# A fused graph layer: products of the key sums behind a step's sums, four mixing groups ahead of the first sums, block 1 of x loaded and normalised first, a reload without one of its waits

**Trace summary.** One profiled execution on the slowest core, in us unless ns is written; L12 is line 12 of the kernel. 1 busy time (PEld: TensorE's weight loads), 2 busy tenths in 40 slices (PEclk: granted clock), 3 DMA queues, 4 the chain that ended last, 5 costly groups with the idle time before them and its releaser, 6 DMA issues.

```text
span 1186.5 us, 12944 instructions
## 1 busy us (share of the span) xinstructions
PE 1075.7 (91%) x3580; PEld 620.9 (52%) x3580; DVE 744.7 (63%) x1164; ACT 618.0 (52%) x2204; POOL 563.0 (47%) x587
## 2 busy tenths in 40 slices
PE   6898489999999999998989998969999988999995
PEld 4787245555565565554645454536556645444442
DVE  7642779888988989887877775877535521122211
ACT  2445688897988988787787697233000000111110
POOL 0277777777777777777676640040000041222210
PEclk9899789999989999999799899989999999999998
DMA  9667445545544444447774546733333122322221
GB/s 217 214 221 247 140 133 151 153 133 154 153 134 133 116 135 134 136 134 249 245 249 142 151 121 201 235 126 131 97 116 120 37 70 71 105 84 88 85 82 44
DMA packets 77424, 168.58 MB, mean 142 GB/s; under 512 B 23220, under 2 KB 39804, under 8 KB 77355
## 3 DMA queue, kind: packets, MB, share of 16 engines
q0 software_dynamic: 40448, 87.71, 26.6%
q1 hardware_dynamic: 36349, 79.53, 20.4%
q10 hardware_dynamic: 558, 0.52, 0.1%
HBM read 134.89 MB, written 34.32 MB: 143 GB/s over the span
## 4 chain that ended last, share of the span: by engine, by line
PE 72%; DVE 10%; POOL 6%; issue 4%; ACT 3%; DMA 3%; DVEq 0%; ACTq 0%; SPq 0%; POOLq 0%
PE ps L1373 42%; PE ps L1487 23%; POOL arena L499 6%; PE ps L1589 2%; DMA XR<-xr_tab,nidx 2%; DVE arena L1036 1%; DVE arena L1037 1%; DVE sc L1038 1%; ACT arena L675 1%; PE ps L1621 1%; PE ps L1576 1%; DMA arena<-o_d 1%; PE ps L1393 1%; PE ps L1381 1%; DVE arena L1056 1%
## 5 line engine op out<-in xcount | busy, mean ns | idle before, releaser
L499 POOL DMA_INDIRECT arena<-xl_tab,TAB x420 | 397.1, 945 | 145.8 <-issue 123.1
L1487 PE MATMUL ps<-WT,blk 128*125 128x512 f32 x960 | 424.3, 597 | 1.2 <-ACT WT L599 1.2
L1487 PEld LDWEIGHTS ps<-WT,blk 128*125 128x125 f32 x960 | 180.1, 190 | 211.8 <-issue 208.8
L675 ACT ACTIVATE arena<-arena,sc 128x64 f32<-128x64 f32 x1056 | 256.7, 333 | 1.4
L1373 PE MATMUL ps<-WT,blk 128*125 (+3 forms) x632 | 249.5, 551 | 8.3 <-DVE arena L1271 3.3
L1373 PEld LDWEIGHTS ps<-WT,blk 128*125 128x125 f32 x632 | 115.6, 190 | 129.2 <-issue 121.5
L1373 PE MATMUL ps<-arena,ident 128*128 128x256 f32 x498 | 129.0, 413 | 31.9 <-DVE arena L1059 16.6
L675 ACT ACTIVATE ps<-arena,sc 128x64 f32<-128x64 f32 x624 | 151.2, 297 | 0.0
L1373 PEld LDWEIGHTS ps<-arena,ident 128*128 128x128 f32 x498 | 102.9, 209 | 66.5 <-issue 34.3
L1036 DVE TENSOR_TENSOR arena<-arena,ps 128x2560 f32<-128x2560 f32 x42 | 118.5, 2821 | 1.4
L1037 DVE SCALAR_TENSOR_TENSOR arena<-arena,ps 128x2560 f32<-128x2560 f32 x42 | 118.5, 2820 | 1.4
(11 more groups left out here) (299 smaller groups left out, 1066.7 us busy)
## 6 DMA issues: line engine op xcount, KB each, us to landing
blk<-xnT_d SPq DMA_DIRECT2D x20, 500.0 KB, 6.8
WT<-in_L_ffn_w_dram SPq DMA_DIRECT2D x4, 2048.0 KB, 17.1
arena<-xl_tab,TAB POOLq DMA_INDIRECT x420, 2.8
o_d<-oo SPq DMA_DIRECT2D x40, 128.0 KB, 2.1
xnT_d<-WT SPq DMA_DIRECT2D x5, 1000.0 KB
q_d<-wraw SPq DMA_DIRECT2D x10, 500.0 KB
arena<-q_d SPq DMA_DIRECT2D x10, 500.0 KB
arena<-in_x_dram SPq DMA_DIRECT2D x10, 500.0 KB
```

The costliest lines, as they stand in the source:

```text
L499: g.indirect_dma_start(XL[:, r, j, :], None, xl_tab[:, :], bass.IndirectOffsetOnAxis(TAB[:, q, j:j + 1], 0)).then_inc(xl_here[r], 16)
L675: last = a.mul(to, m, sc[:, r, j, h:h + 1])
L1487: last = mm(ps[n % 3][0:PR, :], XB[i % 2][:, c, :], wt[:, w, c, half], start=c == 0, stop=c == KD - 1)
```

**Old kernel.**

| what | value |
|---|---|
| median of 3 runs | 1185.92 us |
| profiled execution, its own time | 1188.29 us |
| its span in the trace | 1186.5 us |
| TensorE (PE) busy | 1075.7 us, 91% |
| VectorE (DVE) busy | 744.7 us, 63% |
| ScalarE (ACT) busy | 618.0 us, 52% |
| GpSimd (POOL) busy | 563.0 us, 47% |
| mean granted TensorE clock | 0.959 |
| PE share of the chain that ended last | 72% |
| mixing matmuls (960) | 424.3 us |
| gathers of xl rows (420) | 397.1 us |

**Computes.**

```python
xn = _layernorm(x)
# graph branch
g = rmsnorm(xn) * rms_w @ W_down                # [1250, 256]
xl, xr = g @ Wl, g @ Wr                         # 4 heads of 64
e = einsum(leaky_relu(xl[src] + xr[dst], 0.2), att)
p = exp(e - segment_max(e, dst)[dst])
out = segment_sum(p * xl[src], dst) / segment_sum(p, dst)
gnn = out @ W_up
# mixing branch
Q, K, V = _l2norm(xn @ W_q.T), _l2norm(xn @ W_k.T), xn @ W_v.T
mix = Q * (sum(K * V, axis=rows) / n)           # the sum over all rows is the "key sum"
x = x + gnn + mix
x = x + ffn(_layernorm(x))                      # shared expert + top-1 of two
```

**Patch.**

- `mix_groups`: step 0 takes groups 0 to 3; the other 56 are spread over the 40 remaining steps. TensorE issues all four of step 0 ahead of the first `sum_messages`; ScalarE evacuates groups 0 and 1 ahead of its first weighting, VectorE groups 2 and 3 behind its first message.
- `wide_sums` (the products that spread the key sums over all rows) stand behind the mixing groups and sums of their step, 3 steps apart in place of 2, and VectorE's copies of them likewise.
- Block 1 of x is loaded ahead of W_down, Wl, Wr and att, and its statistics and factors are taken ahead of W_down's scaling and the search; the folding of Wl and Wr with att comes behind the search's first steps; the first hidden block is split in two halves around one product of the search.
- The read-back of the chunk sums no longer waits for the gathers of the last chunk.

```diff
--- before.py
+++ after.py
@@ -36,6 +36,7 @@
 RING = 4
 MIX_STEPS = QC - 1
 GROUPS = 6 * T
+FIRST = 4
 SORTED = T + 1
 PAD = 1 << 14
 TABS = 7
@@ -287,7 +288,10 @@
         def mix_groups(u):
-            return range(GROUPS * u // MIX_STEPS, GROUPS * (u + 1) // MIX_STEPS) if u < MIX_STEPS else ()
+            if u == 0:
+                return range(0, FIRST)
+            spread = lambda v: FIRST + (GROUPS - FIRST) * v // (MIX_STEPS - 1)
+            return range(spread(u - 1), spread(u)) if u < MIX_STEPS else ()
         in_psum = lambda q: PS_FROM <= q < QC - 2
         sum_bank = lambda q: 5 if PS_FROM - 1 <= q < QC - 1 else 5 + q % 2
@@ -338,11 +342,11 @@
                 sp.dma_start(W_BUFS[i], W[r * 128:r * 128 + 128, :]).then_inc(w_ld[i % 4], 16)
             load_rows_of_x(0)
+            load_rows_of_x(1)
             sp.dma_start(wd, W_down.rearrange("(k p) h -> p k h", p=128)).then_inc(ld_wd, 16)
             sp.dma_start(wl, Wl.rearrange("(k p) h -> p k h", p=128)).then_inc(ld_wd, 16)
             sp.dma_start(wr, Wr.rearrange("(k p) h -> p k h", p=128)).then_inc(ld_wd, 16)
             sp.dma_start(att8[:, :], att.rearrange("h d -> (h d)").partition_broadcast(128)).then_inc(ld_wd, 16)
-            load_rows_of_x(1)
             load_rows_of_x(2)
             sp.wait_ge(tab_ready, 1)
             sp.dma_start(edge_tab.rearrange("(p b) w -> p b w", p=PR), tab_sb).then_inc(tab_stored, 16)
@@ -429,7 +433,6 @@
                     sp.dma_start(to, w).then_inc(ff_w if u < 2 * MIX_STEPS // 3 + 3 else w2_here, 16)
             for i in range(2):
                 sp.wait_ge(o_stored[i], 1 + 16 * (QC // 2 - 1))
-            sp.wait_ge(xl_here[(QC + 1) % RING], 16 * (G + 1) * ((QC - 1) // RING + 1))
             for i in range(3):
                 load_sums(i)
             sp.wait_ge(kq_act, 4 * T)
@@ -706,6 +709,8 @@
                     last = a.activation(nk[:, t:t + 1], ssk[:, t, 0:1], ACT.Sqrt, bias=ssk[:, t, 1:2])
                 last.then_inc(nk_act, 1)
+            key(0)
+            key(1)
             weigh(0, 0)
             weigh(1, 1)
             for u in range(QC - 2):
@@ -715,7 +720,7 @@
                 for n in mix_groups(u):
                     if n >= 4 * T:
                         query(n)
-                    elif n % 4 < 2:
+                    elif n % 4 < 2 and u:
                         key(n)
                 if u < 2 * KD:
                     r, h = u // 2, u % 2
@@ -920,16 +925,36 @@
             at.add(v.tensor_copy(rmsw[:, :], ps[3][:, 0:KD]))
             row_stats(0)
             row_factors(0)
+            row_stats(1)
             dve.wait_ge(search_pe, 2)
             for i in range(RK):
                 c = slice(512 * i, min(512 * i + 512, N))
                 last = TT(less[:, c], ps[5 + i][0:PR, 0:c.stop - c.start], nrow[0:PR, c], ALU.is_lt)
             last.then_inc(search_dve, 1)
             at.wait()
+            row_factors(1)
             dve.wait_ge(ld_wd, 64)
             for k in range(KD):
                 last = TS(wd[:, k, :], wd[:, k, :], rmsw[:, k:k + 1], None, ALU.mult)
             last.then_inc(wd_ready, 1)
+            dve.wait_ge(search_pe, 3)
+            v.memset(ix[:, 2, T:], float(E))
+            v.tensor_copy(ix[:, 2, 0:T], ps[3][0:PR, 0:T]).then_inc(search_dve, 1)
+            dve.wait_ge(search_dve, 2)
...
+            TT(ix[:, 7, 0:T], ix[:, 5, 0:T], ix[:, 6, 0:T], ALU.mult).then_inc(search_dve, 1)
             TS(att2[:, :], att8[:, :], NEG_SLOPE, None, ALU.mult)
             at.link(TS(att8[:, :], att8[:, :], 1.0 - NEG_SLOPE, None, ALU.mult))
             for i, w in enumerate((wl, wr)):
@@ -937,26 +962,6 @@
                 last = RED(wlin[:, :, H * i:H * i + H], heads_view(tmpX), AXX, ALU.add)
                 at.link(last)
             dve.sem_inc(wlin_ready)
-            dve.wait_ge(search_pe, 3)
-            v.memset(ix[:, 2, T:], float(E))
-            v.tensor_copy(ix[:, 2, 0:T], ps[3][0:PR, 0:T]).then_inc(search_dve, 1)
-            dve.wait_ge(search_dve, 2)
...
-            TT(ix[:, 7, 0:T], ix[:, 5, 0:T], ix[:, 6, 0:T], ALU.mult).then_inc(search_dve, 1)
-            row_stats(1)
-            row_factors(1)
             at.link(TT(ix[:, 8, 0:T], ix[:, 4, 0:T], ix[:, 5, 0:T], ALU.add))
             dve.wait_ge(search_pe, 5)
             at.add(v.memset(ix[:, 9, 0:T], 0.0))
@@ -1143,6 +1148,8 @@
             score(0, 0, 1)
             score(1, 1, 1)
             message(0, 0)
+            for n in range(2, FIRST):
+                key_value(n)
             for u in range(QC):
                 if u + 2 < QC:
                     score(u + 2, u + 2, (u + 2) // RING + 1)
@@ -1166,11 +1173,11 @@
                 if u in NORM_STEPS:
                     key_scales(NORM_STEPS.index(u))
                 for h in range(2):
-                    if u == NORM_STEPS[-1] + 7 + 2 * h:
+                    if u == NORM_STEPS[-1] + 7 + 3 * h:
                         dve.wait_ge(g_wide, h + 1)
                         v.tensor_copy(gbc[:, 512 * h:512 * h + 512], ps[3][0:PR, :]).then_inc(g_dve, 1)
                 for n in mix_groups(u):
-                    if n < 4 * T and n % 4 >= 2:
+                    if n < 4 * T and n % 4 >= 2 and u:
                         key_value(n)
             dve.wait_ge(kq_act, 4 * T)
             TT(rq[:, :], ssq[:, :, 0], ssq[:, :, 1], ALU.add).then_inc(ssq_sum, 1)
@@ -1393,13 +1400,15 @@
                         last = nc.tensor.transpose(ps[(4 * b + j) % 3][:, c * PR:c * PR + PR], wraw[0:PR, j // 2, at_c:at_c + 128], ident[0:PR, 0:PR])
                     last.then_inc(xT_pe, 1)
-            def hidden(b):
-                pe.wait_ge(xT_act, 4 * b + 4)
-                pe.wait_ge(hT_act, b)
-                for h in range(2):
+            def hidden(b, halves=range(2)):
+                if halves[0] == 0:
+                    pe.wait_ge(xT_act, 4 * b + 4)
+                    pe.wait_ge(hT_act, b)
+                for h in halves:
                     last = chain(ps[4][:, h * BR:h * BR + BR].rearrange("p (t r) -> p t r", t=2),
                                  [(wd[:, k, h * 128:h * 128 + 128], xnT[b][:, :, k, :]) for k in range(KD)])
-                last.then_inc(hT_pe, 1)
+                if halves[-1] == 1:
+                    last.then_inc(hT_pe, 1)
             def left_right(b):
                 pe.wait_ge(hT_act, b + 1)
@@ -1427,9 +1436,10 @@
                 last = chain(ps[3][0:PR, t:t + 1], [(less[:, nodes], onesb[:, 0:1])] + [(passed_row[:, k, nodes], row_len[:, 0:1]) for k in range(RK)])
             last.then_inc(search_pe, 1)
             pe.wait_ge(wd_ready, 1)
-            hidden(0)
+            hidden(0, (0,))
             pe.wait_ge(search_dve, 2)
             chain(ps[3][0:PR, 16:16 + T], [(shiftA, ix[:, 2, 0:T]), (shiftB, ix[:, 2, 1:T + 1])]).then_inc(search_pe, 1)
+            hidden(0, (1,))
             pe.wait_ge(search_dve, 3)
             mm(ps[3][0:PR, 32:32 + T], before, ix[:, 7, 0:T], start=True, stop=True)
             mm(ps[3][0:PR, 48:48 + T], ones[0:PR, 0:PR], ix[:, 7, 0:T], start=True, stop=True).then_inc(search_pe, 1)
@@ -1543,9 +1553,6 @@
                 sum_messages(QC - 2, QC - 2)
             for u in range(QC - 1):
-                for h in range(2):
-                    if u == NORM_STEPS[-1] + 6 + 2 * h:
-                        wide_sums(h)
                 if u == QC - 2:
                     for n in list(mix_groups(u))[:-1]:
                         mix(n)
@@ -1553,10 +1560,13 @@
                     continue
                 for i, n in enumerate(mix_groups(u)):
                     mix(n)
-                    if i == 0:
+                    if i == (0 if u else FIRST - 1):
                         if u - 3 in NORM_STEPS:
                             global_sums(NORM_STEPS.index(u - 3), u)
                         sum_messages(u, u)
+                for h in range(2):
+                    if u == NORM_STEPS[-1] + 6 + 3 * h:
+                        wide_sums(h)
                 if u < 2 * KD:
                     transpose_query(u // 2, u % 2)
```

More of the change, by code:

```diff
@@ L932, in _ @@
             last.then_inc(wd_ready, 1)
[L933 to L939, removed]
             dve.wait_ge(search_pe, 3)
@@ L957, in _ @@
             TT(ix[:, 7, 0:T], ix[:, 5, 0:T], ix[:, 6, 0:T], ALU.mult).then_inc(search_dve, 1)
-            row_stats(1)
-            row_factors(1)
+            TS(att2[:, :], att8[:, :], NEG_SLOPE, None, ALU.mult)
+            at.link(TS(att8[:, :], att8[:, :], 1.0 - NEG_SLOPE, None, ALU.mult))
+            for i, w in enumerate((wl, wr)):
+                at.link(TT(tmpX, w, att2[:, None, :].to_broadcast([128, 2, HID]), ALU.mult))
+                last = RED(wlin[:, :, H * i:H * i + H], heads_view(tmpX), AXX, ALU.add)
+                at.link(last)
+            dve.sem_inc(wlin_ready)
             at.link(TT(ix[:, 8, 0:T], ix[:, 4, 0:T], ix[:, 5, 0:T], ALU.add))
```

**Estimate beforehand.** The prediction took TensorE's work in order, GpSimd's gathers (the loop's floor, 13.75 us a period) and the vector work between them as setting the pace. Sum: 1185.9 - 5 (front) - 10 (loop) = 1171 us, range 1163 to 1180.

**Outcome.** Faster: a run takes 1.3% less time than it did.

The changed kernel takes 1172.64 us (median of 4 runs, 1166.69 to 1174.19) where the kernel before takes 1187.19 us in the same comparison: the ratio is 0.987, with a 95% interval of 0.9829 to 0.9911. It is faster, by 14.6 us. A second comparison of the same two kernels, with new runs of both, gave 1170.1 against 1185.97 us, ratio 0.9871 (0.9845 to 0.9896). The profiled execution after has a span of 1169.8 us, 16.7 us less than before.

The account below looks back on a forecast made before the run.

Parts of the forecast that it names:

- taking the statistics of x's block 1 earlier: Front: block 1's statistics follow block 0's, so everything behind the transposes, the edge index included, moves up 5 us.
- Block 1's transposes were forecast for 32.5 us: Front: search products and first hidden block end near 32 as before, so block 1's transposes start near 32.5.
- the forecast allowed 1 us for that: Front: the down-projection weights land behind 1 MB more, which may cost 1 us.
- the gathers' loss of about 7 us: Loop: at chunk 35 TensorE holds gathers 6.9 us behind pace; with 1.40 groups a step, not 1.46, that should go.
- the products' new place adds to that: Loop: products now stand behind their step's work; with the groups, last in-loop sums stored 10 to 15 us earlier.
- the first sum comes 5 us later: Loop start: three more groups of about 7 us fill TensorE's 16.21 us wait; first sum near 154, before chunk 4's gathers.
- of the loop's gain 9 to 10 us reach the end: Loop end: segment maxima wait for the last chunk's scores, so only 9 to 10 us count before the reload at 715.00.
- the forecast of 15 us: Whole kernel: 5 us from the front and 10 from the loop, taken off 1185.9 us.
- its loop term: Loop: 9 to 10 us gained before the reload at 715.00, entered in the sum as 10.
- its front term: Front: 5 us gained by earlier block 1 statistics, entered in the sum as 5.
- strongest way to a slower kernel: Loop: early evacuations delay the ring's refill, every gather period slips; at a lower clock 1192 us; chance of slower 0.06.
- the wait taken from the read-back of the chunk sums: Reload at 715.00: its removed wait was over by then and gives nothing.

**Why the prediction was right, and where a step was off.**

The main cause of the measured outcome is the new place of the products that spread the key sums over the rows. By itself it took the kernel from 1184.98 to 1177.96 us (ratio 0.9947, 0.9931 to 0.9964). The new front alone took 3.7 us off, and four mixing groups ahead of the first sums alone nothing clear of the noise (ratio 0.9993, 0.9969 to 1.0017). The whole change without the products' new place was not run. Before, TensorE had to run them at the head of a step, and they wait for VectorE, which makes the key sum only after it has scored the chunk two ahead. The last sum before them, the last lines of scoring, the key sum, and the products with the group behind them, in the timeline before:

```profile
616.62 2.75 PE L1373 MATMUL ps<-arena,ident 128*128 128x256 f32 x12
...
622.57 0.23 DVE L1044 TENSOR_TENSOR sc<-sc,MR 128x40 f32<-128x40 f32 x1
...
622.94 0.17 DVE L1153 TENSOR_SCALAR gsum<-gsum 128x8 f32<-128x8 f32 x1
...
623.16 1.46 PE L1514 MATMUL ps<-ident,gsum 128*125 128x128 f32 x8 [3.79 <-DVE gsum L1153]
624.41 8.44 PE L1487 MATMUL ps<-WT,blk 128*125 128x512 f32 x16
```

TensorE had ended its last sum at 619.4 and stood until 623.16. VectorE was itself late there, as it had waited for that chunk's rows of xr:

```profile
612.30 0.17 DVE L1034 TENSOR_TENSOR pen<-TAB,ngf 128x10 f32<-128x10 int32 x1 [6.12 <-DMA XR<-xr_tab,nidx]
```

That gather had been issued 6.9 us late, behind an earlier stop of the gathers near 594 us. The second set waits for VectorE's copy of the first:

```profile
655.28 2.07 PE L1514 MATMUL ps<-ident,gsum 128*125 128x128 f32 x8 [3.51 <-DVE blk L1171]
657.15 9.14 PE L1487 MATMUL ps<-WT,blk 128*125 128x512 f32 x16
```

The waits are 3.79 and 3.51 us. The groups of 16 behind them took 8.44 and 9.14 us in place of 7.03; the granted clock was 0.82 and 0.72 in the stretches from the products to the end of the group (1.00 in both after); that is another 3.5 us. TensorE had no slack to make this up, each of the following sums was late, a ring slot comes free only with its sum, and the gathers, which set the pace of the loop, stopped for 0.92, 2.87, 3.67 and 2.88 us: 10.3 us. These four stops do not need the earlier one: with only the groups ahead that one was absent, TensorE waited 7.30 and 3.51 us at the products, and the gathers stopped four times for 11.7 us. With the products alone moved behind the step's groups and sum, they wait for nothing, and 2.1 us of stops are left.

Point by point:

- Forecast: taking the statistics of x's block 1 earlier gives 5 us. About right in size: the first gather of xr rows starts 4.9 us earlier in the changed kernel, and the new front alone took 3.7 us off the time (ratio 0.9969, 0.9947 to 0.9990). The way was partly another. Block 1's transposes were forecast for 32.5 us; they start at 35.18 (before 37.68):

```profile
25.84 5.33 PE L1380 MATMUL ps<-WT 128*128 128x250 f32 x16 [0.50 <-DVE WT L938]
...
31.36 3.62 PE L1380 MATMUL ps<-WT 128*128 128x250 f32 x16
...
35.18 1.94 PE L1400 MATMUL ps<-ident,wraw 125*128 125x125 f32 x16
...
36.95 4.39 PE L1380 MATMUL ps<-WT,blk 128*125 128x256 f32 x24
```

The hidden block starts at 25.84 us, some 1.5 us later than before, as VectorE now scales W_down at 23.60 and not at 21.84: block 1's statistics stand ahead of it, and the loads behind 1 MB more made it wait a further 0.33 us (the forecast allowed 1 us for that). The first half of the hidden block took 5.33 us, the second 3.62; the first ran at a lower clock. The granted clock of these stretches after (length, busy us of PE, PEld, DVE, ACT, POOL, then the clock, DMA share, GB/s):

```profile
25.80:31.20 5.40, 5.36 (x19) 4.53 (x19) 0.77 (x5) 0.00 (x0) 0.00 (x0) 0.68 0.89 230
...
35.10:41.10 6.00, 6.00 (x43) 5.50 (x43) 5.46 (x18) 3.41 (x7) 0.00 (x0) 1.00 1.02 295
```

TensorE had waited 0.99 us before the search's products and 0.50 before the hidden block. So 2.5 us came from an earlier start. The rest came behind it, from the clock. Before, TensorE idled 4.88 us ahead of the transposes and then ran at half clock:

```profile
37.60:41.10 3.50, 3.42 (x17) 3.42 (x18) 3.36 (x7) 3.20 (x6) 0.00 (x0) 0.50 1.00 350
41.10:46.50 5.40, 5.40 (x25) 4.58 (x25) 2.14 (x6) 1.41 (x3) 0.00 (x0) 0.77 0.92 379
```

The transposes took 3.60 us there and take 1.94 now; the table products behind them 5.63 and now 4.39: 2.9 us. Of the two, 5.4 us together, 4.9 reach the first gather. The idle stretch ahead of the dense one was paid twice here.

- Forecast: with three more groups in TensorE's first wait and fewer in each later step, the gathers' loss of about 7 us goes; the products' new place adds to that, without a price of its own. This is the step that failed. Nearly all that the gathers were to gain was put down to the groups, and with the groups ahead alone the kernel took 1182.89 against 1184.98 us, ratio 0.9993: TensorE carried its lead to the products and waited 7.30 us there in place of 3.79. With the products' place alone changed it took 1177.96 us. The 7 us stop itself proved to come in some executions only: it stands in two of four traces with the old spread of the groups and in none of four with the new. In the whole change the groups can be worth something: with them taken back out it took 1175.12 us, with them 1170.10.

- Forecast: the first sum comes 5 us later, near 154 us. It came at 144.56, 1.7 us earlier than before. Four groups of 7 us from 122.96 end near 151, and the front's 5 us bring that to 146; the forecast's 154 fits neither. No term of the sum hung on it.

- Forecast: of the loop's gain 9 to 10 us reach the end, because the last chunk's scores are bound by gathers that gain only about 7 us. That the loop's end has two limits, the read-back and the last chunk's scores, stands: with the groups ahead alone the chain that ended last went through the scores. The size is off. In the profiles the gathers gained 16 us in the loop, as their pace had been read only up to chunk 35 (6.9 us behind); from there to chunk 41 they lost another 9.3 us behind the products. The read-back started 15.0 us earlier beyond the front's 4.9. Of the 19.9 us together, 3.2 were lost behind the loop in the profiled execution, at a lower clock that another execution of the same program did not have, and the profiled executions lie 16.6 us apart where the medians lie 14.6. So the forecast of 15 us came near the measured gain partly by luck: its loop term was too small for what the gathers gained and rested on the wrong part of the change, and its front term was above the 3.7 us that the front alone gave.

- Forecast of the strongest way to a slower kernel: the evacuations ahead of the first weighting make the refill of the ring of gathered rows late. It did not happen. The first weighting did start behind them, at 133.33 us, but the first sum started at 144.56 and was done at 147.0, and no gather at the ring's first refill stopped for more than 0.3 us.

- Forecast: the wait taken from the read-back of the chunk sums gives nothing. The traces agree: the read-back is issued 0.05 us after the last in-loop sum is stored, and the last gather had been issued 17 us before. It was not run by itself.

**What to carry to other kernels.**

An instruction that waits for another engine's late result belongs behind all work of its step that others wait for, not ahead of it. TensorE, which works in the order of its program, gave away at such a place the lead that it had built up (7.30 us of waiting in place of 3.79), and the lead alone showed no gain. Where a steady producer paces a loop, take its ideal pace from two of its starts, carry it on to its last one, and add up each place where it falls behind: that gives what a change can win in the loop, and names the lines that cost it. And a profiled execution can hold a stall that only some executions have; before counting it in full, look at whether the spread of the times has room for it.

**What the runs showed of the hardware that was not expected.**

- An idle stretch of TensorE cost more than the wait. After 4.88 us of idleness the next 3.5 us ran at a granted clock of 0.50, which is 1.2 of 2.4 GHz, and the 16 transposes took 3.60 us instead of the 1.94 that they took in the changed kernel, at a granted clock of 1.00.
- The landing of a gather of xr rows took 2.8 us in the median and 8.85 us while a 2 MB weight load ran (issued at 545.74 us, the gather at 544.99; both from the kernel before), with GpSimd's own pace unchanged at 1.25 us a gather: its busy time does not show the delay. The Trainium skill (Perfetto Trace Analysis, DMA Instruction — SWDGE (GPSIMD)) says that the profiler's end of such an instruction is the end of descriptor generation and not of the data's movement; the trace agrees, with 0.95 us for the instruction that took 8.85 us to land.
- A program that is the same up to that point met the delay in one step or the next, 13 us apart (553.93 and 566.84 us). The executions with the old spread of groups that met it in the earlier step had a stop of the gathers of 7 us near 594, two of two, and those that met it in the later one had none, two of two.
